# Two-layer cross-attention and expert feed-forward: tile 1's second expert product turned so that tokens stream

## The edit

Tile 0's second feed-forward stays as it is. In tile 1's, `y1` takes the weights as the stationary operand and streams the 512 tokens, in three split passes like those of `h1`. ACT now also makes the high part of each silu chunk (`hi1`), and the low part is a subtraction that goes to POOL for even and to DVE for odd steps (`lo1`). `y1` stands one step later. Its result has features on partitions, so the routing weight must vary along the free axis: PE turns tile 1's weights (`rT1`), ACT copies them out, SP writes them to DRAM and reads them back onto all partitions; `acc1` multiplies by them and adds to a turned sum, and at the end `aT` turns the sum back in two halves, DVE adds each to the residual, and each half is stored. ACT and POOL split tile 1's second weights in a seventh stream. Buffers are shared anew to make room, and `MERGE` is another string throughout.

```diff
+def second_experts_turned():
+    steps = []
+    for j in range(E1 * C1 + LAG):              # LAG = 5
+        if j < E1 * C1:
+            steps += [("h1", j)]
+        if 0 <= j - 1 < E1 * C1:
+            steps += [("s1", j - 1), ("hi1", j - 1)]
+        if 0 <= j - 2 < E1 * C1:
+            steps += [("lo1", j - 2)]
+        if 0 <= j - 4 < E1 * C1:
+            steps += [("y1", j - 4)]
+        if 0 <= j - LAG and (j - LAG) % C1 == C1 - 1:
+            steps += [("acc1", (j - LAG) // C1)]
+    return steps + [("aT", 0), ("store", 0), ("aT", 1), ("store", 1)]
...
+           + [of(0, second_experts()), of(1, second_experts_turned()), of(1, [("w21s", p) for p in range(SUBS)])])
...
+def lo_on_dve(j):
+    return j % 2
...
+        def rest_of_s1(eng, j):
+            eng.wait_ge(hi_ready, j + 1)
+            ...
+            return eng.tensor_tensor(s1_lo[j % 2][:, :], s1t[:, j % 6, :], s1_hi[j % 3][:, :].bitcast(F32), ALU.subtract)
...
@@ SP
+                if name == "rT1":
+                    wait_emptied(sp, 0, name, j, t)
+                    sp.dma_start(r_rows.rearrange("a (e n) -> (a e) n", n=TILE), rT[t][0:E1, :]).then_inc(r_sent, 16)
+                    sp.wait_ge(r_sent, 16)
+                    for i in range(E1 // 2):
+                        sp.dma_start(r_b[:, 2 * i:2 * i + 2, :].rearrange("p a n -> p (a n)"),
+                                     r_rows[:, 2 * TILE * i:2 * TILE * i + 2 * TILE].broadcast_to([P, 2 * TILE])
+                                     ).then_inc(r_spread[i], 16)
...
@@ PE
+                elif name == "rT1":
+                    pe.wait_ge(route_ready[t], 2)
+                    wait_free(pe, b, name, j, t)
+                    for n in range(SUBS):
+                        mm = pe.transpose(BANK[b][0:E1, P * n:P * n + P], r1[t][:, n, :], ident[:, :])
+                    mm.then_inc(full[b], 1)
+                elif name == "aT":
+                    pe.wait_ge(acc_ready, E1 - 1)
+                    for n in range(2):
+                        at = P * (2 * j + n)
+                        mm = pe.transpose(BANK[b][:, P * n:P * n + P], accT[:, at:at + P], ident[:, :])
+                    mm.then_inc(full[b], 1)
...
+                elif name == "y1" and t:
+                    c = j % C1
+                    yb = banks_of(name, j - c + C1 - 1, t)[0]
+                    wait_lo(pe, j)
+                    if c == 0:
+                        wait_free(pe, yb, name, j + C1 - 1, t)
+                    hi, lo = s1_hi[j % 3][:, :], s1_lo[j % 2][:, :]
+                    w_hi, w_lo = part_hi[j // W11][:, j % W11, :], part_lo[j // W11][:, j % W11, :]
+                    pe.matmul(BANK[yb], w_lo, hi, start=(c == 0), stop=False)
+                    pe.matmul(BANK[yb], w_hi, hi, start=False, stop=False)
+                    pe.matmul(BANK[yb], w_hi, lo, start=False,
+                              stop=(c == C1 - 1)).then_inc(full[yb] if c == C1 - 1 else y1_done, 1)
...
@@ ACT
+                    act.activation(s1t[:, j % 6, :] if t else th1[:, j % 2, :], BANK[b], ACT.Tanh,
+                                   scale=0.5).then_inc(th1_ready[t], 1)
+                elif name == "hi1":
+                    act.activation(s1_hi[j % 3][:, :], s1t[:, j % 6, :], ACT.Copy).then_inc(hi_ready, 1)
+                elif name == "w21s":
+                    act.activation(part_hi[j], w21_sb[:, W11 * j:W11 * j + W11, :], ACT.Copy).then_inc(w21_hi_done, 1)
...
@@ DVE
+                elif name == "acc1" and t:
+                    dve.tensor_tensor(added if j else accT[:, :], BANK[yb], r_b[:, j, :], ALU.mult).then_inc(free[yb], 1)
+                    if j:
+                        dve.tensor_tensor(accT[:, :], accT[:, :], added, ALU.add).then_inc(acc_ready, 1)
+                elif name == "aT":
+                    flat = x_at[t][:, 2 * j:2 * j + 2, :].rearrange("p s d -> p (s d)")
+                    dve.tensor_tensor(flat, BANK[b][:, 0:2 * P], flat, ALU.add).then_inc(free[b], 1)
...
@@ POOL
+                elif name == "w21s":
+                    pool.tensor_tensor(part_lo[j], w21_sb[:, W11 * j:W11 * j + W11, :], part_hi[j].bitcast(F32),
+                                       ALU.subtract).then_inc(w21_split, 1)
+                elif name == "lo1" and not lo_on_dve(j):
+                    rest_of_s1(pool, j).then_inc(lo_by_pool, 1)
```

More of the change, by code:

```diff
@@ L48 @@
 LOW = -3.0e38
+LAG = 5
 UNREAD = (TILE, TILE, 2 * P)
@@ L140, in second_scores, with second_routes @@
     return steps
-def second_routes():
+def second_routes(t):
     return [("oT", 0), ("wo", 0), ("res1", 0), ("ln_stats", 4), ("ln_apply", 4), ("T", 4), ("gate", 1),
-            ("route_a", 1), ("route_b", 1), ("route_c", 1)]
+            ("route_a", 1), ("route_b", 1), ("route_c", 1)] + [("rT1", 0)] * t
 def second_experts():
@@ L171, in attention @@
     return (steps + first_keys(t) + first_scores(t) + first_routes(t) + second_keys() + second_scores()
-            + second_routes())
+            + second_routes(t))
 STREAMS = ([of(t, attention(t)) for t in range(TILES)] + [of(t, first_experts()) for t in range(TILES)]
[L176 to L184, removed]
+           + [of(0, second_experts()), of(1, second_experts_turned()), of(1, [("w21s", p) for p in range(SUBS)])])
+MERGE = ("000000000000000000000000000000000000001001000110110101100101110001111122221211101111222222111112"
+         "221212211221212122212222212212222212222222122212212222222222201202222122110010103013330033333333"
+         "333003303300003000300333000333330333033333303333330333333030333333333031331330301414044414440104"
+         "410416441444444414441444414441444414441114414444411114114444414444441464464444444446441444144444"
+         "444414441444414444414414444141541555515454515545555555555555555555555555555555555555555555555555"
+         "555555555555555555555555555555555555555555555555555555555555555555555555555555555555555555555555"
+         "55555555555555555")
 def woven():
@@ L209, in banks_of @@
         return [2 + j]
-    if name in ("k1", "q1", "gate", "oT"):
+    if name in ("k1", "q1", "gate", "oT", "rT1"):
         return [0]
@@ L225, in banks_of @@
         return [4] if j == SUBS - 1 else []
+    if name == "aT":
+        return [5 + j]
     if name == "h1":
@@ L258, in sems @@
             return [sem(f"{name}_{t}") for t in range(TILES)]
-        A_hi = sb("A_hi", [P, H0, D], F32R)
-        A_lo = sb("A_lo", [P, H0, D], F32R)
+        A = sb("A", [P, 2 * H0, D], F32R)
+        A_hi, A_lo = A[:, 0:H0, :], A[:, H0:2 * H0, :]
         Cw = sb("Cw", [P, 2, H0 // 2, D])
@@ L269, in build_program @@
         w21_sb = sb("w21_sb", [P, E1 * C1, D])
+        w21_end = sb("w21_end", [P, E1 * C1 // 2, D], F32R)
         packed = sb("packed", [P, PACK_WIDTH])
@@ L289, in build_program @@
         ctx_t = per_tile("ctx_t", [P, TILE])
[L290 to L293, removed]
+        x_at = per_tile("x_at", [P, SUBS, D])
         z = per_tile("z", [P, SUBS, D])
@@ L324, in build_program @@
         tz = sb("tz", [P, SUBS, D])
-        rT = sb("rT", [E0, TILE])
+        rT = [turned[0:E0, :] for turned in zT]
         kp = sb("kp", [P, H0, TILE])
@@ L338, in build_program @@
         g0, s0, th1, s1 = work[:, 0:3, :], work[:, 3:6, :], work[:, 6:8, :], work[:, 8:12, :]
+        s1t = work[:, 0:6, :]
+        W11 = E1 * C1 // SUBS
+        s1_hi = [sb("s1_hi_0", [P, TILE], F32R), sb("s1_hi_1", [P, TILE], F32R), in_hi[0]]
+        s1_lo = [sb("s1_lo_0", [P, TILE], F32R), in_lo[0]]
+        part_hi = [(w10_lo if p // 2 else w10_hi)[:, W11 * (p % 2):W11 * (p % 2) + W11, :] for p in range(SUBS)]
+        part_lo = [(w21_end if p // 2 else A)[:, W11 * (p % 2):W11 * (p % 2) + W11, :] for p in range(SUBS)]
+        r_b = kp
+        accT = zT[1]
+        added = z[1][:, :, :].rearrange("p s d -> p (s d)")
+        r_rows = nc.dram_tensor("r_rows", [1, E1 * TILE], F32, kind="Internal").ap()
         raw10, raw11 = work[:, 0:4, :], work[:, 4:12, :]
-        raw11_in, W11 = raw11.rearrange("p a (b f) -> p (a b) f", f=P), E1 * C1 // SUBS
+        raw11_in = raw11.rearrange("p a (b f) -> p (a b) f", f=P)
         ps01 = ctx.enter_context(nc.psum_tensor("ps01", [P, 2, TILE], F32))
@@ L366, in build_program @@
         w11_split = sem("w11_split")
+        w21_hi_done = sem("w21_hi_done")
+        w21_split = sem("w21_split")
+        r_sent = sem("r_sent")
+        r_spread = [sem(f"r_spread_{i}") for i in range(E1 // 2)]
+        hi_ready = sem("hi_ready")
+        lo_by_pool = sem("lo_by_pool")
+        lo_by_dve = sem("lo_by_dve")
+        y1_done = sem("y1_done")
+        acc_ready = sem("acc_ready")
         banding = sem("banding")
@@ L402, in wait_free, with wait_y1_done, wait_lo @@
                 eng.wait_ge(free[b], use(b, name, j, t) - 1)
+        def wait_y1_done(eng, j):
+            if j % C1 == C1 - 1:
+                wait_full(eng, banks_of("y1", j, 1)[0], "y1", j, 1)
+            else:
+                eng.wait_ge(y1_done, j - j // C1 + 1)
```

(111 more changed lines are left out.)

5 lines of the change are left out of this document (3 added, 2 removed).

## The computation

```python
logits = einsum('bsd,ed->bse', x, choice)
k_w, k_idx = top_k(softmax(logits), 2)
cw = sum(one_hot(k_idx, 8) * k_w[..., None], axis=-2)
y = zeros_like(xt)
for e in range(8):                       # F = 512 hidden units, D = 128
    h = silu(xt @ W1[e]) @ W2[e]
    y = y + cwt[:, e:e + 1] * h
x = x + y
```

## Where the time went without the edit

| | |
|---|---|
| time, median of 3 runs | 299.11 us (296.36 to 328.08) |
| profiled execution, its time | 298.18 us |
| profiled execution, span of the slowest core | 296.6 us |
| spans of the 8 cores | 291.8 to 296.6 us |
| busy share of the span: PE, DVE, ACT, POOL | 91%, 70%, 58%, 26% |
| 250 to 290 us, busy of each 10 us: PE | 10.00 |
| the same: DVE | 5.29 to 6.32 |
| the same: ACT | 3.59 to 4.03 |
| the same: POOL | 0.00 |
| granted PE clock from 200 us on | 1.00 |
| last matmul ends, last `acc1` begins and ends | 292.92, 293.02, 294.15 us |
| share of the chain that ended last: L662, the matmuls of `y1` | 20% |

### Its profile

One profiled execution on the slowest core, in us unless ns is written; L12 is line 12 of the kernel. 1 busy time (PEld: TensorE's weight loads), 2 busy tenths in 40 slices (PEclk: granted clock), 3 DMA queues, 4 the chain that ended last, 5 costly groups with the idle time before them and its releaser, 6 DMA issues.

```text
span 296.6 us, 6291 instructions; the slowest of 8 cores (291.8 to 296.6 us)
## 1 busy us (share of the span) xinstructions
PE 268.4 (91%) x1966; PEld 208.0 (70%) x1966; DVE 209.0 (70%) x578; ACT 172.1 (58%) x424; POOL 78.2 (26%) x72
## 2 busy tenths in 40 slices
PE   7699696998999949878999699999999999999995
PEld 4553273544688747556888577777889899999994
DVE  0505778789688887997979777788645867555554
ACT  2355958979866673885766944558524334334330
POOL 2116017595666544531455311000000100000000
PEclk9779999999999995997999999999999999999999
DMA  5999200000000000000000000000000000000000
GB/s 132 305 320 335 111 2 0 0 0 4 1 0 2 3 1 0 1 2 0 2 3 1 2 0 3 0 0 3 2 2 0 1 6 31 2 1 2 1 2 35
DMA packets 2080, 9.81 MB, mean 33 GB/s; under 512 B 240, under 2 KB 384, under 8 KB 1536
## 3 DMA queue, kind: packets, MB, share of 16 engines
q1 hardware_dynamic: 2048, 9.41, 10.2%
HBM read 8.88 MB, written 0.52 MB: 32 GB/s over the span
## 4 chain that ended last, share of the span: by engine, by line
PE 73%; DVE 11%; issue 6%; ACT 6%; DMA 2%; DVEq 0%; POOL 0%; SPq 0%; ACTq 0%; POOLq 0%
PE ps L662 20%; PE ps L446 10%; PE ps L448 8%; PE ps L447 8%; PE ps L577 6%; PE ps L486 4%; DVE x L984 3%; PE ps L529 3%; PE ps L625 2%; DMA ctx_t<-ctxT 2%; PE ps L605 2%; PE ps L614 2%; PE ps L511 2%; DVE mx L790 2%; ACT kp L700 1%
## 5 line engine op out<-in xcount | busy, mean ns | idle before, releaser
L776 ACT ACTIVATE work<-ps 128x512 f32<-128x512 f32 x64 | 38.5, 602 | 62.1 <-PE ps L448 59.9
L662 PEld LDWEIGHTS ps<-w_sb,work 128*128 128x128 f32 x512 | 65.6, 191 | 7.5 <-issue 3.1
L662 PE MATMUL ps<-w_sb,work 128*128 128x128 f32 x512 | 67.3, 276 | 0.3 <-DVE x_in L1003 0.3
L992 DVE SCALAR_TENSOR_TENSOR work<-work,ps 128x512 f32<-128x512 f32 x64 | 42.6, 679 | 21.7 <-ACT work L776 21.5
L1059 POOL TENSOR_TENSOR work<-work 128x512 f32<-128x512 f32 x32 | 40.9, 1278 | 42.6 <-ACT work L764 42.6
L984 DVE SCALAR_TENSOR_TENSOR x<-ps,r,x 128x128 f32<-128x128 f32 x128 | 35.9, 342 | 5.6 <-PE ps L577 4.3
L577 PEld LDWEIGHTS ps<-w,work 128*128 128x128 f32 x256 | 32.4, 192 | 9.1 <-issue 7.6
L577 PE MATMUL ps<-w,work 128*128 128x128 f32 x256 | 35.2, 281 | 2.2 <-POOL work L1059 2.2
L761 ACT ACTIVATE work<-work 128x512 f32<-128x512 f32 x32 | 20.2, 632 | 25.2 <-DVE work L971 25.2
L1032 POOL TENSOR_TENSOR rs<-vv,minus_half 128x4 f32<-128x4 f32 (+1 forms) x8 | 9.7, 1215 | 87.7 <-DVE vv L847 84.7
L971 DVE TENSOR_SCALAR work<-ps,packed 128x512 f32<-128x512 f32 x32 | 23.7, 744 | 5.2 <-PE ps L448 5.2
(11 more groups left out here) (140 smaller groups left out, 470.2 us busy)
## 6 DMA issues: line engine op xcount, KB each, us to landing
work<-w SPq DMA_DIRECT2D x1, 2048.0 KB, 17.8
w_sb<-w SPq DMA_DIRECT2D x1, 2048.0 KB, 26.7
work<-w10T SPq DMA_DIRECT2D x1, 1024.0 KB, 11.3
w<-w20T SPq DMA_DIRECT2D x1, 1024.0 KB, 19.8
ex<-qk SPq DMA_DIRECT2D x1, 512.0 KB, 4.7
ctx_t<-ctxT SPq DMA_DIRECT2D x2, 256.0 KB, 9.0
x_in<-x SPq DMA_DIRECT2D x2, 256.0 KB, 9.0
pt<-vo SPq DMA_DIRECT2D x1, 512.0 KB, 8.0
```

The source lines that it names most:

```text
L662: mm = pe.matmul(BANK[yb][:, P * s:P * s + P], s1[:, j % 4, P * s:P * s + P], w21_sb[:, j, :], start=(c == 0 and s == 0), stop=(c == C1 - ...
L776: act.activation(th1[:, j % 2, :], BANK[b], ACT.Tanh, scale=0.5).then_inc(th1_ready[t], 1)
L992: dve.scalar_tensor_tensor(out=s1[:, j % 4, :], in0=th1[:, j % 2, :], scalar=1.0, in1=BANK[hb], op0=ALU.add, op1=ALU.mult).then_inc(free[h ...
```

## Expected

Tile 1's second feed-forward was taken as bound by TensorE's matmuls. The terms -6.1 (shorter steps), +1.3 (stalls) and +1.8 (longer end, weights' turning) gave -3.0 us, from about 297.5 to 294.5 us, range 291 to 299.

## On the chip

The edit cost 1.3% of the run time.

The changed kernel took 300.62 us (median of 4 executions, 299.27 to 327.63) beside 297.74 us of the kernel before (294.69 to 328.08). The ratio is 1.0133, with a 95% interval of 1.0071 to 1.0195: slower by 1.3%, less than 2% and clear of the noise. The longest times of both kernels are executions in which one die was held at a lower clock, and the ratios leave those out.

The account below looks back on a forecast made before the run.

Parts of the forecast that it names:

- the cost of VectorE's and GpSimd's new work: Tile 1's second feed-forward: added work lands on engines with room, VectorE at 1.36 us a step, GpSimd at 0.64.
- the growth of the end: After tile 1's last steps: later last low part and longer closing operations; 1.8 us with the weights' turning of 0.3 included.
- The three passes: Tile 1's y1 as three passes like h1: a step needs 1.40 us instead of 1.59, saving 6.1 us over 32 steps.
- VectorE's load: Tile 1's second feed-forward: silu 0.68, low part 0.34, multiply and add 0.34 us, together 1.36 us, 97% of the step.
- 1.3 us given back: Tile 1's second feed-forward: semaphores and in-order stalls make a step 1.44 us, giving back 1.3 us of the saving.
- the last low part: End of tile 1's second feed-forward: it comes later than TensorE could use it, about 0.7 us.
- the longer closing sequence: Kernel's end: multiply, add, turning and half addition replace four narrow additions, about 1.9 for 1.1 us.
- The turning of the weights on TensorE: Tile 1's routing weights turned on TensorE: adds 0.3 us.
- Their way through memory: Routing weights' way through memory: has some ten microseconds before the first acc1 and should not show.
- The way to a slower kernel: VectorE's chunk order stalls TensorE to 1.60 us a step, 2 us route wait, longer end: 301 us; over 2% slower 0.12.
- A time within 2% of before: Whole kernel: time within 2% of the kernel before, chance 0.68; faster by over 2% had 0.2.

## Afterwards

### Why the prediction was wrong

A time of 294.5 us was forecast, within 291 to 299, 3 us under the kernel before; measured were 300.62 us, 1.3% slower than before (interval 0.7 to 2.0%). The step that failed is the cost of VectorE's and GpSimd's new work: it was summed from durations of operations that do not disturb each other. Two more terms were off, the growth of the end and the new order of the early steps. Against the forecast these are 1.7, 2.2 and 1.3 us.

**The main cause.** On VectorE, every add of the turned sum reads two SBUF operands, and six of the seven wait for the low-part subtraction that GpSimd runs at that time. Beside GpSimd the add takes 1.23 to 1.42 us, without 0.69, and VectorE needs 6.04 to 6.17 us for four steps, where TensorE needs 5.6. With the product written to PSUM, so that the add has one SBUF operand, all adds took 0.69 us, the stretch from the last turning ahead of tile 1's second feed-forward to the end fell from 61.6 to 58.5 us, and the kernel to 297.12 us. With GpSimd's operation cut from 512 to 8 columns and the add unchanged, the adds took 0.69 us too, and the kernel 296.30 us. The waits cost 3.0 us; without them the time lies inside the range that was forecast. This agrees with the Trainium skill, SBUF — State Buffer, section "Who interferes with whom": a VectorE instruction with two SBUF inputs contends with a GpSimd instruction that reads SBUF, and the second one blocks rather than shares. By that rule the silu and the multiply, with one input in PSUM, should not wait, and the trace agrees (0.68 us beside GpSimd).

The sign stood in the kernel before, in an earlier stage. The same small VectorE operation with two SBUF operands took 0.22 us for one tile and 1.31 for the other, beside a GpSimd operation and ending 0.08 us after it:

```profile
54.39 0.22 DVE L934 TENSOR_TENSOR gd<-gl,m 128x64 f32<-128x64 f32 x1
...
115.49 1.31 DVE L934 TENSOR_TENSOR gd<-gl,m 128x64 f32<-128x64 f32 x1
...
115.42 1.30 POOL L1059 TENSOR_TENSOR work<-work 128x512 f32<-128x512 f32 x1 [0.83 <-ACT work L764]
```

**The second cause.** The change also rewrote the order of the steps ahead of the changed stage. That order alone, in the kernel before, made the mean span of the cores 1.3 us longer, with a mean granted clock of 0.970 rather than 0.981, though the kernel's time did not move clear of the noise (ratio 1.0039, 0.9982 to 1.0096). With the old early order and the adds freed, the kernel took 294.32 us, ratio 0.9939 to the kernel before, and the clock was 0.981 again. In the profiled executions the clock stood at its lower level, 1.2 GHz, between 20 and 230 us for 8.9 us in the mean of the cores in both kernels with the old order, and for 13.7 to 15.8 us in the six with the new one. TensorE waited before its clock fell: on the changed kernel's slowest core it waited 2.30 us for GpSimd until 102.34 us, with the clock at 1.00 to 103 us and at 0.50 from 104 to 113 us (first line below). The kernel before has 0.56 us of waiting at that product on its slowest core (second line); its clock stood at 1.00 to 110 us, and at 0.50 from 111 to 117 us, behind waits of 1.26 and 2.65 us for VectorE. In the 20 us from 100 us on TensorE was busy 14.46 us at a mean clock of 0.74, against 15.54 us at 0.83 before. At 1.2 GHz a pass of 512 columns in the chain took 0.43 us, at 2.4 GHz 0.23. All eight cores of the changed kernel have the longer wait, but the clock fell before 104 us on five of them and not before 108 us on the other three, so that it brings the lower clock is argued and not shown. Which step of the order does it was not separated.

```profile
102.34 1.13 PE L655 MATMUL ps<-w,work 128*128 128x128 f32 x8 [2.30 <-POOL work L1218]
...
103.69 1.13 PE L577 MATMUL ps<-w,work 128*128 128x128 f32 x8 [0.56 <-POOL work L1059]
```

**Point by point.**

- The three passes save 0.19 us a step, 6.1 us in all: right. The trace has 0.23 us for each pass, a step of 1.40 us wherever TensorE is the limit, and ahead of the last `h1` stand 27 products of 0.70 us where there were 28 of 0.89, which is 18.9 against 24.9 us, 6.0 us less.
- VectorE's load was put at 1.36 us a step by summing durations, with 1.44 us for in-order stalls, and 1.3 us given back. This is the step that failed, in its mechanism. As work it was even too high: operations that follow at once start 0.60 us apart, not 0.68, and freed of the waits VectorE kept to the 5.60 us of four steps. What was missing is the wait for GpSimd. In the kernel before, no VectorE operation with two SBUF operands met GpSimd in this stage, since GpSimd was at 0.00 of each 10 us, and the rows that the forecast used were of undisturbed operations. GpSimd was counted as an engine of its own with room (0.64 us a step), and the waits cost 3.0 us where 1.3 stood for all stalls.
- The end was forecast to grow by 1.5 us (0.7 for the last low part, 0.8 for the longer closing sequence), and it grew by 3.7, the term that was most off in size: from the start of the last pass of the last `h1` to the end of the span the kernel before needed 296.6 - 288.94 = 7.7 us, and the kernel with the product in PSUM 296.3 - 284.94 = 11.4. About half of it is TensorE waiting twice for low parts (by the starts of its passes it had 0.8 and 1.0 us idle between its last five products). The other half is the closing sequence: from the last product's end to the span's end 3.7 us before and 5.5 after, for a multiply, an add, two turnings, two additions and a store in place of four narrow additions and a store. With the last low part but one made by VectorE, and the last one ahead of expert 6's multiply and add, the stretch to the end was only 0.2 us shorter, so these two moves do not give it back; no other order of the end was tried.
- The turning of the weights on TensorE costs about 0.35 us: right. Their way through memory was to be hidden: right, but only just, since the first multiply waited 0.2 us for it. TensorE did not wait for the routes.
- The way to a slower kernel was named, VectorE as the limit with a longer end, but without the wait for GpSimd, and it was held unlikely. Its 301 us is near the measured time by luck: a step took 6.04 / 4 = 1.51 us and not 1.60, TensorE did not wait for the routes, and the early order, which it left out, made up for that. A time within 2% of before was held likeliest (0.68) and came, but on the other side of zero. The sum took the reordering of the early steps as free; nothing was in the sum for it.

The terms now sum to -6.0 + 0.35 + 3.7 + 3.0 + 1.3 = +2.35 us. The mean span of the cores rose by 2.1 us in the profiled executions, and by 2.7 us when the changed kernel was run again (295.18 against 292.46).

### What to carry to other kernels

When work is laid on VectorE and GpSimd at once, list the VectorE operations that read two SBUF operands: each may wait for a whole GpSimd operation, and the durations of undisturbed operations do not show it. Look in the trace for a line of one shape with two durations far apart. Writing one operand to PSUM frees them. When an engine change comes with a new hand-made order of all steps, price the order by itself: here it cost 1.3 us of the mean span in stages that the change does not touch. And at the end of a kernel count the chain, not the throughput: a split that is faster per step is one with more operations between the last input and the store.

### What the runs showed of the hardware

- The wait is visible in VectorE's own duration, not as idle time: the blocked add starts at its usual time and ends 0.55 us after GpSimd's end. So VectorE's busy share of 9.2 to 9.4 of 10 us looked like work, and some of it was waiting.
- It goes in the other direction too. GpSimd's subtraction, issued first, kept 1.27 to 1.31 us. But in the kernel before a GpSimd addition that started 0.22 us into a VectorE subtraction with two SBUF operands took 1.61 us (1.60 to 1.61 on all eight cores), and the same addition 1.26 us later in the kernel, with no such operation beside it:

```profile
52.29 0.68 DVE L869 TENSOR_TENSOR in_lo<-zT,in_hi 128x512 fp32r<-128x512 f32 x1
...
52.51 1.61 POOL L1055 TENSOR_TENSOR x<-x,z 128x512 f32<-128x512 f32 x1 [0.74 <-DVE z L795]
...
108.89 1.26 POOL L1055 TENSOR_TENSOR x<-x,z 128x512 f32<-128x512 f32 x1 [2.79 <-DVE z L795]
```

- The same subtraction takes 0.69 us on VectorE and 1.29 on GpSimd. The Trainium skill, GPSIMD Engine Reference, section "Engine selection", has GpSimd at about twice the time for two-input operations, and the trace agrees.
